# Chunk states of a selective-scan layer: two pairs of heads in one three-term product, with x turned and projected further ahead

### What does this kernel compute?

```python
# per head h; chunks c of the sequence, carried state of size [64, 128]
scores  = einsum('bcihn,bcjhn->bcijh', Cc, Bc) * Ldec * dtc        # inside a chunk
y_intra = einsum('bcijh,bcjhp->bcihp', scores, xc)
dlast   = exp(cum[:, :, -1:, :] - cum)
states  = einsum('bcjh,bcjhn,bcjhp->bchpn', dtc * dlast, Bc, xc)   # what this change is about
prev    = scan: s[c+1] = exp(cum[c, -1]) * s[c] + states[c]        # carried over chunks
y_inter = einsum('bcihn,bchpn->bcihp', Cc * exp(cum), prev)
y       = y_intra + y_inter + D * x
g       = y * silu(gate);  g = g * rsqrt(mean(g*g over a group) + eps) * norm_w
out     = g @ out_w.T
# ahead of it: layernorm, proj = x @ in_proj_w.T, a causal convolution of four taps and silu;
# behind it: layernorm, residual, and a small mixture of low-rank experts
```

### What was edited?

The states of two pairs are computed together, as three fp32r products with 256 columns each instead of plain fp32 products with 128: `Bt` and the weighted x (`xw`) are each kept as a high and a low part. ScalarE writes the high part of `Bt`, VectorE the low one. GpSimd weights x in three operations (high part, full value, difference), at the head of its slot. Chunks 0 and 1 of both pairs fill the bank pW; VectorE copies and advances them, and then chunk 2 goes into the same bank (`carry_last`, `advance_last`). `carry` runs every second slot. x is projected three pairs ahead, behind `across`, and turned two pairs ahead. The score products of the next unit stand earlier in the slot.

```diff
-        Bt = sb("Bt", [P, CH, P])
+        Bt = sb("Bt", [P, 2, CH - 1, P], F32R)
-        xw = sb("xw", [P, (CH - 1) * P])
-        prev = sb("prev", [P, CH - 1, P])
+        xw = sb("xw", [P, 2, 2, CH - 1, P], F32R)
+        xf = sb("xf", [P, (CH - 1) * P])
+        prev = sb("prev", [P, CH - 1, 2, P])
...
# TensorE
                 def turn(q):
                     pe.wait_ge(silued, conv_at["x", q] + 1)
                     if q > 0:
-                        pe.wait_ge(state_ok, q)
+                        pe.wait_ge(xdt_ok, q)
+                    if q >= 2:
+                        pe.wait_ge(state_ok, q // 2 * 2)
...
                 def across(q):
                     pe.wait_ge(ce_ok, q + 1)
-                    pe.wait_ge(state_ok, q + 1)
+                    pe.wait_ge(carried, q // 2 * 2 + 2)
                     for c in range(CH - 1):
+                        if c == CH - 2:
+                            pe.wait_ge(state_ok, q + 1)
...
+                def states_of(c, bank):
+                    m = 0
+                    for bl, xl in ((0, 0), (0, 1), (1, 0)):
+                        mm = pe.matmul(bank.rearrange("p (q d) -> p q d", q=2), Bt[:, bl, c, :], xw[:, xl, :, c, :],
+                                       start=(m == 0), stop=(m == 2))
+                        m += 1
+                    return mm
+
                 def carry(q):
-                    pe.wait_ge(xw_ok, q + 1)
+                    pe.wait_ge(xw_ok, q + 2)
                     if q % XC == 0:
                         pe.wait_ge(bt_ok, q // XC + 1)
-                    for c in range(CH - 1):
-                        mm = pe.matmul(pW[:, c * P:(c + 1) * P], Bt[:, c, :], xw[:, c * P:(c + 1) * P],
-                                       start=True, stop=True)
-                    mm.then_inc(states, 1)
+                    states_of(0, pW[:, 0:2 * P])
+                    states_of(1, pW[:, 2 * P:4 * P]).then_inc(states, 1)
+
+                def carry_last(q):
+                    pe.wait_ge(carried, q + 2)
+                    states_of(2, pW[:, 0:2 * P]).then_inc(last_states, 1)
...
                 for k in SLOTS:
-                    if k > 0 and is_pair(k + 2):
-                        project("x", k + 2)
                     if is_pair(k):
                         within(k)
+                        if k == 0:
+                            carry(0)
+                            carry_last(0)
                         across(k)
-                    if is_pair(k + 1):
-                        turn(k + 1)
+                    if is_pair(k + 2):
+                        turn(k + 2)
+                    if is_pair(k + 3):
+                        project("x", k + 3)
...
+                    if p == SCORE and u + 1 < UNITS:
+                        score(u + 1)
+                    if p == SCORE + 1 and u + 1 < UNITS:
+                        turn_b(u + 1)
...
-                    if is_pair(k + 2):
+                    if k % 2 == 0:
+                        if is_pair(k + 2):
+                            project("g", k + 2)
+                    elif is_pair(k + 2):
+                        carry(k + 1)
                         project("g", k + 2)
-                    if is_pair(k + 1):
-                        carry(k + 1)
+                        carry_last(k + 1)
...
# VectorE, at the end of a slot: advance_last(k + 1); after scale_c(k + 1): advance(k + 1), when k is odd
+                def state_after(q, i, c, bank):
+                    for h in range(2):
+                        cols = slice(h * HD, (h + 1) * HD)
+                        at = i * P + h * HD
+                        ins = dve.scalar_tensor_tensor(out=prev[:, c, i, cols], in0=prev[:, c - 1, i, cols],
+                                                       scalar=cdec[:, (q + i) % 4, h, c - 1:c],
+                                                       in1=bank[:, at:at + HD], op0=ALU.mult, op1=ALU.add)
+                    return ins
...
# GpSimd
                 def weigh_x(q):
...
+                    if q >= 2:
+                        pool.wait_ge(last_states, q // 2)
-                    pool.tensor_tensor(by_chunk_head(xw[:, :], CH - 1),
-                                       by_chunk_head(xdt[:, q % 2, 0:(CH - 1) * P], CH - 1),
-                                       tok_bc(q, DL, CH - 1), ALU.mult).then_inc(xw_ok, 1)
+                    pool.tensor_tensor(by_chunk_head(w_hi, CH - 1), src, tok_bc(q, DL, CH - 1), ALU.mult).then_inc(xw_step, 1)
+                    pool.tensor_tensor(by_chunk_head(xf[:, :], CH - 1), src, tok_bc(q, DL, CH - 1), ALU.mult).then_inc(xw_step, 1)
+                    pool.wait_ge(xw_step, 2 * q + 2)
+                    pool.tensor_tensor(w_lo, xf[:, :], w_hi.bitcast(F32), ALU.subtract).then_inc(xw_ok, 1)
```

More of the change, by code:

```diff
@@ L128, in layer @@
         (par_in, wdt_in, bias_in, a_in, ffn_in, ce_ok, cum_out, ec_out, consts, item, tapped, tap, conved, silued, gated, turned, xdt_ok,
-         xw_ok, states, carried, state_ok, cdec_ok, lagged, exped, s_ok, intra, inter, y_ok, g_ok,
-         g_hi, g_lo, squared, ss_sum, ones_mm, ss_ok, r_step, r_ok, o_mm, acc_ok, score_mm, gm_ok, bt_mm, bt_ok,
+         xw_step, xw_ok, states, last_states, carried, state_ok, cdec_ok, lagged, exped, s_ok, intra, inter, y_ok, g_ok,
+         g_hi, g_lo, squared, ss_sum, ones_mm, ss_ok, r_step, r_ok, o_mm, acc_ok, score_mm, gm_ok, bt_mm, bt_hi, bt_ok,
          wc_hi, wc_lo, wo_hi, wo_lo) = (
@@ L133, in layer @@
                 "par_in wdt_in bias_in a_in ffn_in ce_ok cum_out ec_out consts item tapped tap conved silued gated turned xdt_ok "
-                "xw_ok states carried state_ok cdec_ok lagged exped s_ok intra inter y_ok g_ok "
-                "g_hi g_lo squared ss_sum ones_mm ss_ok r_step r_ok o_mm acc_ok score_mm gm_ok bt_mm bt_ok "
+                "xw_step xw_ok states last_states carried state_ok cdec_ok lagged exped s_ok intra inter y_ok g_ok "
+                "g_hi g_lo squared ss_sum ones_mm ss_ok r_step r_ok o_mm acc_ok score_mm gm_ok bt_mm bt_hi bt_ok "
                 "wc_hi wc_lo wo_hi wo_lo").split())
@@ L252, in layer @@
                 (("x", 0), pO[1]), (("pc", 0), pY), (("pr", 0), pO[0]), (("pq", 0), pW), (("g", 0), pO[2]),
-                (("x", 1), pO[3]), (("g", 1), None)):
+                (("x", 1), pO[3]), (("g", 1), None), (("x", 2), None)):
             add_item(key, bank)
         for k in SLOTS:
-            if is_pair(k + 2):
-                add_item(("x", k + 2))
+            if is_pair(k + 3):
+                add_item(("x", k + 3))
             if extra_of(k):
@@ L309, in layer @@
         for k in brought:
-            keys = [("x", k + 4)] if is_pair(k + 4) else []
+            keys = [("x", 2)] if k == -2 else []
+            if is_pair(k + 5):
+                keys.append(("x", k + 5))
             if extra_of(k + 2):
@@ L492, in _ @@
                     store_wc(n)
+                load_raw(NRAW)
+                load_raw(NRAW + 1)
                 store_cum(0)
@@ L501, in _ @@
                     store_wc(n)
-                for n in range(NRAW, len(raw_at)):
+                for n in range(NRAW + 2, len(raw_at)):
                     if raw_slot[n] < 0:
@@ L573, in bank_free, with project @@
                         pe.wait_ge(fo_ok, q + 1)
-                def project(kind, q):
+                def project(kind, q, first=0, last=KT):
                     n, w, u = item_at[kind, q], w_at[kind, q], unit_of(kind, q)
[L577 to L585, removed]
+                    if first == 0:
+                        if kind == "b":
+                            pe.wait_ge(x_lo, CH * (u // GROUPS + 1))
+                        if is_split(kind, q):
+                            pe.wait_ge(wc_lo, split_n[w])
+                        else:
+                            pe.wait_ge(wc_in[w % NW], 16 * load_n[w])
+                        bank_free(n)
+                    for k in range(first, last):
                         for wl, xl in ((0, 0), (0, 1), (1, 0)):
@@ L588, in project @@
                                            xT[:, (u // GROUPS) % 2, xl, k, :],
-                                           start=(m == 0), stop=(m == 3 * KT - 1))
-                            m += 1
-                    mm.then_inc(item, 1)
+                                           start=(k == 0 and wl + xl == 0), stop=(k == KT - 1 and wl == 1))
+                    if last == KT:
+                        mm.then_inc(item, 1)
                 def turn(q):
@@ L595, in turn @@
                     if q > 0:
-                        pe.wait_ge(state_ok, q)
+                        pe.wait_ge(xdt_ok, q)
+                    if q >= 2:
+                        pe.wait_ge(state_ok, q // 2 * 2)
+                    if q % XC == 3 and q > XC:
+                        pe.wait_ge(ss_ok, q // XC)
                     for c in range(CH):
@@ L619, in across @@
                     pe.wait_ge(ce_ok, q + 1)
-                    pe.wait_ge(state_ok, q + 1)
```

(116 more changed lines are left out.)

### What did one profiled run look like?

One profiled execution on the slowest core, in us unless ns is written; L12 is line 12 of the kernel. 1 busy time (PEld: TensorE's weight loads), 2 busy tenths in 40 slices (PEclk: granted clock), 3 DMA queues, 4 the chain that ended last, 5 costly groups with the idle time before them and its releaser, 6 DMA issues.

```text
span 3304.6 us, 60399 instructions
## 1 busy us (share of the span) xinstructions
PE 3255.1 (99%) x20816; PEld 2653.2 (80%) x20816; DVE 2404.0 (73%) x4137; ACT 2618.1 (79%) x5073; POOL 1537.6 (47%) x1357
## 2 busy tenths in 40 slices
PE   7999999999999999999999999999999999999997
PEld 6888888878878778888887877888888787788885
DVE  7777778887777777777677776777767777666666
ACT  7999999898877777788877777778878777777782
POOL 4666676665444434444344433444343444333443
PEclk9999999999999999999999999999999999999998
DMA  7888888877765656656666555666666655666661
GB/s 267 282 288 288 291 301 279 271 273 272 242 213 201 216 200 211 230 203 211 221 216 217 195 197 204 223 231 211 210 221 213 213 205 198 204 210 220 225 225 42
DMA packets 272940, 746.78 MB, mean 226 GB/s; under 512 B 29952, under 2 KB 99840, under 8 KB 272512
## 3 DMA queue, kind: packets, MB, share of 16 engines
q1 hardware_dynamic: 272640, 742.93, 66.0%
HBM read 627.47 MB, written 115.34 MB: 225 GB/s over the span
## 4 chain that ended last, share of the span: by engine, by line
PE 92%; DVE 5%; issue 1%; ACT 1%; POOL 0%; DMA 0%; DVEq 0%; POOLq 0%; ACTq 0%
PE pA L587 45%; PE pO L656 20%; PE pY L612 7%; PE pW L635 5%; PE pY L623 5%; PE pW L598 4%; DVE conv L1124 2%; PE pA L759 1%; PE pY L681 1%; DVE S L1159 1%; PE pW L672 0%; DVE xdt L1172 0%; PE pY L689 0%; PE pO L759 0%; PE pA L741 0%
## 5 line engine op out<-in xcount | busy, mean ns | idle before, releaser
L587 PE MATMUL pA<-xT,Wc 128*128 128x512 f32 x6876 | 1706.1, 397 | 14.6 <-DVE conv L1124 8.2
L587 PEld LDWEIGHTS pA<-xT,Wc 128*128 128x128 f32 x6876 | 1264.6, 188 | 289.5 <-issue 25.4
L656 PE MATMUL pO<-Wo,gT 128*128 128x512 f32 x3072 | 778.2, 402 | 2.9 <-POOL gT L1570 1.5
L1124 DVE SCALAR_TENSOR_TENSOR conv<-pA,par,conv 128x511 f32<-128x511 f32 x954 | 711.6, 746 | 71.6 <-ACT conv L862 48.9
L656 PEld LDWEIGHTS pO<-Wo,gT 128*128 128x128 f32 x3072 | 565.2, 189 | 131.1 <-issue 12.5
L903 ACT ACTIVATE S<-S,tok 128x128 f32<-128x128 f32 x2048 | 627.6, 389 | 8.3
L1551 POOL TENSOR_TENSOR xw<-xdt,tok 128x384 f32<-128x384 f32 x256 | 222.5, 869 | 769.6 <-DVE xdt L1172 769.6
L1570 POOL TENSOR_TENSOR gT<-y,gT 128x512 fp32r<-128x512 f32 x256 | 348.4, 1361 | 485.8 <-ACT gT L942 485.5
L1579 POOL TENSOR_TENSOR ssq<-ssq,sq 128x512 f32<-128x512 f32 x222 | 314.7, 1418 | 290.9 <-ACT sq L954 290.7
L1180 DVE SCALAR_TENSOR_TENSOR y<-hsT,par,pY 128x512 f32<-128x512 f32 x256 | 190.7, 745 | 355.2 <-PE pY L623 355.2
L887 ACT ACTIVATE sgate<-pA 128x512 f32<-128x512 f32 x255 | 151.4, 594 | 366.9 <-PE pA L587 256.7
(11 more groups left out here) (183 smaller groups left out, 3263.1 us busy)
## 6 DMA issues: line engine op xcount, KB each, us to landing
Wc<-scratch_wc SPq DMA_DIRECT2D x432, 512.0 KB, 5.9
S<-scratch_cum SPq DMA_DIRECT2D x256, 512.0 KB, 4.5
EC<-scratch_ec SPq DMA_DIRECT2D x512, 192.0 KB, 5.9
Wo<-scratch_wo SPq DMA_DIRECT2D x192, 512.0 KB, 5.2
scratch_wc<-Wc SPq DMA_DIRECT2D x144, 512.0 KB, 5.2
scratch_wo<-Wo SPq DMA_DIRECT2D x64, 512.0 KB, 6.0
raw<-in_wc SPq DMA_DIRECT2D x73, 256.0 KB, 6.4
base<-in_wc SPq DMA_DIRECT2D x71, 256.0 KB, 6.4
```

The source lines that it names most:

```text
L587: mm = pe.matmul(bank_of[n][:, :], Wc[:, w % NW, wl, k, :], xT[:, (u // GROUPS) % 2, xl, k, :], start=(m == 0), stop=(m == 3 * KT - 1))
L656: mm = pe.matmul(pO[c][:, :], gT[:, gl, c * P:(c + 1) * P], Wo[:, q % NO, wl, :], start=(p == 0 and m == 0), stop=(p == XC - 1 and m == 2))
L1124: ins = dve.scalar_tensor_tensor(out=conv[:, t % 2, s:], in0=bank_of[n][:, 0:SEQ - s], scalar=tap_of(kind, q, TAPS - 1 - s), in1=conv[:, t ...
```

### What were the times without the change?

| | before |
|---|---|
| median | 3305.78 us |
| profiled execution | 3306.63 us, span 3304.6 us |
| TensorE, matmul / weight load | 3255.1 us (99%) / 2653.2 us (80%) |
| VectorE | 2404.0 us (73%) |
| ScalarE | 2618.1 us (79%) |
| GpSimd | 1537.6 us (47%) |
| granted TensorE clock, mean | 0.996 of full speed |

### Faster or slower?

Change in run time: +0.82%.

| | before | after |
|---|---|---|
| median | 3305.82 us (4 runs) | 3332.87 us (3332.76 to 3335.56, 4 runs) |
| ratio | | 1.0082, 95% interval 1.0068 to 1.0096 |
| profiled span | 3304.6 us | 3331.2 us |
| TensorE matmul busy | 3255.1 us (99%) | 3242.9 us (97%) |
| VectorE | 2404.0 us | 2391.4 us |

A forecast was written before the change was run, and what follows sets the result against it. The prediction took TensorE to bound the steady state: 3305.8 us, less 32 us for the state products, plus 4 us for start and end, gives 3278 us. It put the likeliest at 3276 us, range 3262 to 3302 us.

The forecast's parts named there:

- TensorE's stream gets shorter by 32 to 38 us: State products on TensorE: 1.34 us per two pairs becomes 1.04 us, 38 us over 128, about 32 us after weight loads.
- The few waits for the convolution: TensorE's waits for the convolution may go as well, so the likeliest case was put at 3276 us instead of 3278.
- VectorE's second step fits behind one projection of 2.8 us: Carry on VectorE: its second step needs the bank behind one 2.8 us projection; copy and four updates took about 1.3 us.
- GpSimd has room: Weighting of x on GpSimd: 47% busy and idle 770 us before this operation, so the operand should be ready.
- The size of GpSimd's work: Weighting on GpSimd: three passes instead of one of 0.87 us, some 1.7 us more per 12.9 us slot, about 61% busy.
- The start: Two pairs' weighting, about 5 us, ahead of the first states; with a little at the end, about 4 us lost.
- The rival named as strongest: State products on TensorE: 256-column fp32r entries cost 160 ns, nine 1.44 us, time about 3323 us; slower overall had chance 0.11.

### Why was the prediction wrong?

It said 3276 us, faster; the kernel took 3332.87 us, slower than the 3305.82 us before. The step that failed was not TensorE's sum but the belief that everything behind it would stay hidden: that a change is worth what it takes out of TensorE's own stream.

- **TensorE's stream gets shorter by 32 to 38 us: right.** The prediction put an fp32r entry of 256 columns at 115 ns and allowed 5 ns for the weight load. The trace has 118 ns, 0.28 us less per two pairs and 36 us in all. With the two new causes of waiting taken away the kernel took 3278.89 us, and with the fp32r products then replaced by fp32 ones 3305.38 us, so 26.5 us hang on the products alone. The few waits for the convolution, 8.2 us before, went as it said they might.
- **VectorE's second step fits behind one projection of 2.8 us: wrong, and this is the first cause.** The second step adds chunk 2 to the carried state, once chunks 0 and 1 are done and the bank is filled again. The prediction compared the length of the first step (1.3 us) with TensorE's cover. It didn't ask where the second step stands in VectorE's program. It stands last in the slot (one of the 256 rounds of the main loop), behind norms, softplus steps and the split of output weights; in slots with much of that, the state of chunk 2 is late although its product was long done. TensorE waited 21.5 us in 25 places for it, once 5.14 us. With that step alone moved ahead of the side work the kernel took 3313.78 us, 19.1 us less.
- **GpSimd has room, since it is 47% busy and idled 770 us ahead of the weighting: wrong, and this is the second and larger cause.** The share was an average. The page before already shows 6 and 7 tenths in the first quarter, and the added work brought that to 8 and 9. Nor does idle time ahead of an operation say that the operation may get longer: here GpSimd waited for x from VectorE, and TensorE wants the result of the weighting soon after. With the two added operations left out the kernel took 3300.96 us, 31.9 us less. Entry by entry, 20.1 us of that stood ahead of the state products, 5.8 us ahead of the output products, and 4.7 us came by way of VectorE, which the two operations also slow. Together the two edits gave 54.0 us.
- **The size of GpSimd's work: too small.** It was put at 1.7 us more per slot and 61% busy (its own terms give 60%); measured are 665.7 us more in all, 2.6 us per slot, and 66%. The two added operations take 0.84 and 1.02 us, about as assumed. The rest is that the first of the three now takes 1.75 us instead of 0.84, since at its new place it runs beside VectorE's product of the scores. With both edits it still takes 1.75 us, and the kernel took 3278.89 us with no listed wait of TensorE for it from 100 to 3200 us, so this part did no visible harm.
- **The start: 4 us expected there and at the end together, 9.6 us measured by slot 3.** Two pairs' weighting and both steps of the carry have nothing to run behind there. TensorE waits 2.19 us for the weighted x at 50 us and 1.41 us for VectorE at 53 us, and it is at half clock for 20.5 us in the first 100 us, where it was 6.8 us before. With both edits 7.3 us remain. How the loss divides between the waits and the clock stays open.
- **The rival named as strongest, a 256-column entry at 160 ns, came near the time (3323 us) for a reason that isn't there.** Each of the nine entries took 118 ns. It was also the only way to a slower kernel that had a price, and even its 3323 us lay outside the range of 3262 to 3302 us; a late operand from VectorE or GpSimd had no price at all.

The main cause of the measured outcome: the change saves TensorE 36 us and makes it wait for two helpers instead, for the second step of the carry on VectorE (19.1 us back when that alone was moved) and for the longer weighting on GpSimd (31.9 us back when that alone was cut; 54.0 us both), and 7.3 us more are lost at the start whatever the two do.

### What carries over to other kernels?

When an engine at 99% hands a dependency to one that is less busy, price the wait and not the share: find where the new operation stands in that engine's in-order program, what stands ahead of it in the fullest slot, and how long TensorE can run before it needs the result. A step that another engine waits for goes ahead of side work that nobody waits for. Look at the fullest stretch of the span, since an average of 47% hid a first quarter that the change filled to 9 tenths. And a list of waits is a lower bound: here the listed waits fell by 19.7 us with an edit that gave 31.9 us.

### What did the runs show of the hardware that was not expected?

**GpSimd and VectorE slow each other by where operations fall.** The multiplication of 128x384 took 839 ns on average in the 12 cases in which it overlapped no TENSOR_TENSOR of VectorE, and 1775 ns in the 244 in which it overlapped the score product; the overlap was 1082 ns on average (worked out from the starts and ends in the trace of the kernel after). It isn't the fp32r output: those 12 write fp32r too. Before the change the same multiplication, further on in the slot, had a median of 844 ns. VectorE's score product then met another GpSimd operation, the one that makes the output operand, and was itself the slow one, with a mean of 1682 ns against 1405 after:

```profile
L1159 DVE TENSOR_TENSOR S<-S,Gm x256: 1212/1680/2332, 44.2 to 3241.9; 128x1024 f32<-128x1024 f32 x128
```

It took 1217 ns on average in the 56 cases before in which no GpSimd operation ran at its start, and 1799 ns in the 195 in which the output operand's did.

The Trainium skill, SBUF — State Buffer, section "Who interferes with whom", has it that a VectorE instruction with two SBUF inputs contends with a GpSimd instruction that reads SBUF, that the port pair they share is an exclusive lock, and that the order of issue decides which of the two is blocked. The trace agrees. In one slot of the kernel after:

```profile
276.13 1.22 DVE L1204 TENSOR_TENSOR S<-S,Gm 128x1024 f32<-128x1024 f32 x1
276.29 1.75 POOL L1608 TENSOR_TENSOR xw<-xdt,tok 128x384 fp32r<-128x384 f32 x1 [0.33 <-DVE xdt L1217]
```

The score product starts first and keeps its 1.22 us. The multiplication starts 0.16 us later and ends 0.69 us behind the score product, a little less than the 0.84 us it takes alone.

**The granted clock can fall well inside the kernel.** After the change it was at half speed (1.2 GHz) from 720.4 us for 6.8 us and from 1539.6 us for 3.4 us. The first fall came 3.3 us into the wait of 5.14 us that ended at 722.28 us, the second 0.8 us behind a wait of 1.85 us that ended at 1538.83 us. Inside these stretches the projection entries follow each other every 427 ns, where they take some 230 ns at full speed. With the second step of the carry moved ahead, both waits and both stretches were gone. Entry by entry between these two kernels, 2.2 and 1.7 us were lost behind the two waits in addition to the waits themselves, so a wait can cost more than its own length.
